# GpSimd's share of a fused RNN and LSTM step: in-place state add, and fp16 halves made per group of four steps

## The diff under test

GpSimd adds the state to X in place, with one operation a step where there were four (an fp32 sum into a buffer, the sum again in fp16, the low part, and a copy into X). The fp16 halves are made for four steps at once: in the first step of a group the high parts of the group before (one operation for each C), in the second the low parts. The projections `fig_x` and `o_x` each wait for the low parts of the groups that they read, in place of waits for whole blocks, and VectorE's and ScalarE's waits follow the in-place sum.

```diff
--- before.py
+++ after.py
@@ -97,7 +97,6 @@
         rf = sb("rf", [P, 2, C, B], F32)
         rz = sb("rz", [P, C, B], F32)
         oz = sb("oz", [P, C, B], F32)
-        x1s = sb("x1s", [P, 2, C, B], F32)
         LH = sb("LH", [P, 2, 2, C, B], F16)
         tfig = sb("tfig", [P, 6, B], F32)
         to = sb("to", [P, C * B], F32)
@@ -424,22 +423,27 @@
             def rnn_step(blk, r):
                 n = blk * U + r
                 slot = r % 2
-                x = X[:, :, :, bass.ds(blk * U + r, 1)].rearrange("p c b o -> p (c b o)")
-                h = rf[:, slot].rearrange("p c b -> p (c b)")
-                x1 = x1s[:, slot].rearrange("p c b -> p (c b)")
+                x = X[:, :, :, blk * U + r]
                 pool.wait_ge(s["a_rh"], n + 1)
                 nc.gpsimd.tensor_tensor(RH[:, slot, LO], rf[:, slot], RH[:, slot, HI], ALU.subtract
                                         ).then_inc(s["p_rlo"], 1)
-                nc.gpsimd.tensor_tensor(x1, x, h, ALU.add).then_inc(s["p_x1"], 1)
-                xs = XS[:, (r // G) % 2]
-                nc.gpsimd.tensor_tensor(xs[:, HI, :, r % G, :],
-                                        X[:, :, :, bass.ds(blk * U + r, 1)].rearrange("p c b o -> p c (b o)"),
-                                        rf[:, slot], ALU.add).then_inc(s["p_x1h"], 1)
-                pool.wait_ge(s["p_x1"], 2 * n + 1)
-                pool.wait_ge(s["p_x1h"], n + 1)
-                nc.gpsimd.tensor_tensor(xs[:, LO, :, r % G, :], x1s[:, slot], xs[:, HI, :, r % G, :],
-                                        ALU.subtract).then_inc(s["p_x1l"], 1)
-                nc.gpsimd.tensor_copy(x, x1).then_inc(s["p_x1"], 1)
+                nc.gpsimd.tensor_tensor(x, x, rf[:, slot], ALU.add).then_inc(s["p_x1"], 1)
+                if n >= H and n % H < 2:
+                    split_x1(n // H - 1, n % H)
+
+            def split_x1(k, part_):
+
+                xs = XS[:, k * H // G % 2]
+                at = slice(k * H % G, k * H % G + H)
+                pool.wait_ge(s["p_x1"], H * k + H)
+                for c in range(C):
+                    x = X[:, c, :, k * H:(k + 1) * H].rearrange("p b t -> p t b")
+                    if part_ == HI:
+                        nc.gpsimd.tensor_copy(xs[:, HI, c, at, :], x).then_inc(s["p_x1h"], 1)
+                    else:
+                        pool.wait_ge(s["p_x1h"], C * k + c + 1)
+                        nc.gpsimd.tensor_tensor(xs[:, LO, c, at, :], x, xs[:, HI, c, at, :], ALU.subtract
+                                                ).then_inc(s["p_x1l"], 1)
 
             pool.wait_ge(s["a_xr"], 1)
             nc.gpsimd.tensor_tensor(XR[:, LO, 0], X[:, 0, :, 0:U].rearrange("p b t -> p t b"),
@@ -456,6 +460,8 @@
             for it in range(NB - 1):
                 for r in range(U):
                     rnn_step(it + 1, r)
+            for part_ in (HI, LO):
+                split_x1(T // H - 1, part_)
 
             pool.wait_ge(s["v_oh"], 1)
             TT = nc.gpsimd.tensor_tensor
@@ -557,7 +563,7 @@
                     z = rz[:]
                     act.wait_ge(s["v_rz"], n + 1 - PAIR_FROM * U)
                 if not isinstance(n, int) or n >= 2:
-                    act.wait_ge(s["p_x1h"], n - 1)
+                    act.wait_ge(s["p_x1"], n - 1)
                 nc.scalar.activation(rf[:, r % 2], z, ACT.Tanh, scale=1 / S_RNN)
                 nc.scalar.activation(RH[:, r % 2, HI], z, ACT.Tanh, scale=1 / S_RNN).then_inc(s["a_rh"], 1)
 
@@ -907,7 +913,7 @@
                 V.tensor_tensor(hl, h2[:], hh, ALU.subtract).then_inc(s["v_hl"], 1)
                 if rnn and u % G == 0:
                     rnn_sum(n + U)
-                dve.wait_ge(s["p_x1"], n * 2 + 2)
+                dve.wait_ge(s["p_x1"], n + 1)
                 V.scalar_tensor_tensor(x, h2[:], 0.5, x, ALU.mult, ALU.add).then_inc(s["v_x2"], 1)
 
             dve.wait_ge(s["v_x"], 4)
@@ -1437,14 +1443,18 @@
             def fig_x(turn, i):
 
                 part_ = turn % (U // H)
-                if i == 0 and turn >= 2:
-                    pe.wait_ge(s["a_fig_seed"], turn - 1)
+                if i == 0:
+                    pe.wait_ge(s["p_x1l"], C * (turn + 1))
+                    if turn >= 2:
+                        pe.wait_ge(s["a_fig_seed"], turn - 1)
                 lstm_x(FIG[part_ % 2], i, FIG_TILES[i], part_ * H // G, slice(part_ * H % G, part_ * H % G + H),
                        turn < 2)
 
             def o_x(turn, i):
-                if i == 0 and turn >= 2:
-                    pe.wait_ge(s["a_o_seed"], turn - 1)
+                if i == 0:
+                    pe.wait_ge(s["p_x1l"], C * (turn + 1) * G // H)
+                    if turn >= 2:
+                        pe.wait_ge(s["a_o_seed"], turn - 1)
                 lstm_x(OB[turn % 2], i, O_TILES[i], turn % 2, slice(0, G), turn < 2)
 
             pe.wait_ge(s["v_wlo"], N_RNN)
@@ -1459,11 +1469,9 @@
                     transpose_x(1, r - X_STEPS[0])
                 if r >= FIG_STEP:
                     if r == FIG_STEP:
-                        pe.wait_ge(s["p_x1l"], H)
                         pe.wait_ge(s["v_wlo"], N_RNN + N_LSTM // 2)
                         pe.wait_ge(s["v_const"], 6)
                     fig_x(0, r - FIG_STEP)
-            pe.wait_ge(s["p_x1l"], U)
             for i in range(C):
                 o_x(0, i)
             pe.wait_ge(s["v_wlo"], LSTM_SPLIT)
@@ -1518,12 +1526,8 @@
                                 shared_hidden(it - 1, m, halves)
                             else:
                                 shared_down(it - 1, m, halves)
-                    if u == 0:
-                        pe.wait_ge(s["p_x1l"], it * U + U)
                     part_ = (u // H + 1) % (U // H)
                     if part_ > 0 or not last:
-                        if u == U - H:
-                            pe.wait_ge(s["p_x1l"], it * U + (U + G))
                         for i in ((0, 1), (2,), (3, 4), (5,))[u % H]:
                             fig_x(it * (U // H) + u // H + 1, i)
                     if u in O_STEPS:
```

## The program it belongs to

```python
def rnn(x, h0, Wx, Wh, b):
    xW = einsum('ntd,dh->tnh', x, Wx) + b
    step = lambda h, xw_t: (tanh(h @ Wh + xw_t),) * 2
    return swapaxes(scan(step, h0, xW)[1], 0, 1)

def lstm(x, h0, Wx, Wh, b):
    x_proj = einsum('ntd,df->ntf', x, Wx) + b
    def step(carry, xp_t):
        prev_h, prev_c = carry
        i, f, o, g = split(xp_t + prev_h @ Wh, 4)
        next_c = sigmoid(f) * prev_c + sigmoid(i) * tanh(g)
        next_h = sigmoid(o) * tanh(next_c)
        return (next_h, next_c), next_h
    return swapaxes(scan(step, (h0, 0), swapaxes(x_proj, 0, 1))[1], 0, 1)

x = x + rnn(x, cond_1024, ...)      # x1: what the change makes in another way
x = x + lstm(x, cond_1024, ...)
x = x + experts(x, cond_1024, ...) + shared(x)
x = x + adapter(x, cond_1024, ...)
```

## Baseline

| | |
|---|---|
| time, median of 3 (lowest to highest) | 1120.87 us (1120.48 to 1120.98) |
| span of the profiled execution | 1121.8 us |
| TensorE busy (PE) | 1084.2 us, 97% |
| TensorE weight load (PEld) | 984.9 us, 88% |
| VectorE (DVE) | 809.2 us, 72% |
| ScalarE (ACT) | 588.7 us, 52% |
| GpSimd (POOL) | 398.2 us, 35% |

### Profiler output for the unedited kernel

The page is one execution under the profiler, slowest core; times in us unless marked ns, Lnnn a source line. Parts: engine busy times, 40 slices in busy tenths (PEclk is TensorE's granted clock), DMA queues, the critical chain, the costliest instruction groups (busy, mean ns, idle before and its releaser), DMA issues. The chain is left out here.

```text
span 1121.8 us, 55238 instructions
## 1 busy us (share of the span) xinstructions
PE 1084.2 (97%) x21946; PEld 984.9 (88%) x21946; DVE 809.2 (72%) x3458; ACT 588.7 (52%) x2147; POOL 398.2 (35%) x1373
## 2 busy tenths in 40 slices
PE   6789999999999999999999999899999999999998
PEld 5779999999999999999999987688888888888877
DVE  6567777777777777777777776786666666676697
ACT  4355666666665666566566553433333333334486
POOL 3645555545555555555555430290000000000041
PEclk9758999999999999999999999899999999999999
DMA  8312202101101200000001110000000000000022
GB/s 257 88 32 60 61 23 60 60 24 59 60 25 58 60 23 23 14 23 24 13 4 26 15 15 14 2 2 1 2 2 2 1 2 2 1 4 2 4 89 81
DMA packets 54918, 36.94 MB, mean 33 GB/s; under 512 B 25560, under 2 KB 53514, under 8 KB 54668
## 3 DMA queue, kind: packets, MB, share of 16 engines
q1 hardware_dynamic: 54060, 33.12, 10.4%
q10 hardware_dynamic: 608, 0.30, 0.1%
HBM read 28.42 MB, written 4.98 MB: 30 GB/s over the span
## 5 line engine op out<-in xcount | busy, mean ns | idle before, releaser
L605 ACT ACTIVATE gel<-bank,seq 128x256 f32<-128x256 f32 x256 | 121.7, 475 | 214.6 <-PE bank L1247 210.9
L1245 PE MATMUL bank<-XHL,WE 128*128 128x256 f16 x768 | 210.2, 274 | 7.3 <-DVE XHL L836 3.5
L1245 PE MATMUL bank<-GH,WE 128*128 128x256 f16 x768 | 209.6, 273 | 1.5 <-DVE GH L862 0.9
L1247 PE MATMUL bank<-XHL,WE 128*128 128x256 f16 x768 | 210.1, 274 | 0.0
L1246 PE MATMUL bank<-XHL,WE 128*128 128x256 f16 x768 | 210.0, 273 | 0.0
L1247 PE MATMUL bank<-GH,WE 128*128 128x256 f16 x768 | 209.7, 273 | 0.0
L1246 PE MATMUL bank<-GH,WE 128*128 128x256 f16 x768 | 209.6, 273 | 0.0
L1357 PE MATMUL bank<-LH,seq 128*128 128x16 f16 x6144 | 194.8, 170 | 9.5 <-DVE LH L902 9.1
L1357 PEld LDWEIGHTS bank<-LH,seq 128*128 128x128 f16 x6144 | 171.7, 96 | 28.4 <-DVE LH L902 13.4
L1247 PE MATMUL bank<-seq 128*128 128x64 f16 (+2 forms) x1088 | 164.9, 208 | 0.0
L1246 PE MATMUL bank<-seq 128*128 128x64 f16 (+2 forms) x1088 | 163.6, 208 | 0.0
(11 more groups left out here) (211 smaller groups left out, 2776.4 us busy)
## 6 DMA issues: line engine op xcount, KB each, us to landing
stage<-in_L_cond_ew SPq DMA_DIRECT2D x64, 128.0 KB, 2.2
stage<-in_L_cond_W SPq DMA_DIRECT2D x32, 256.0 KB, 3.6
XHL<-in_x SPq DMA_DIRECT2D x8, 512.0 KB, 9.2
out<-WE SPq DMA_DIRECT2D x16, 256.0 KB, 2.1
stage<-in_L_cond_sw SPq DMA_DIRECT2D x2, 1024.0 KB, 5.3
scratch<-rows SPq DMA_DIRECT2D x96, 8.0 KB, 2.3
stage<-in_L_cond_Wx SPq DMA_DIRECT2D x1, 1024.0 KB, 9.4
stage<-in_L_cond_Wh SPq DMA_DIRECT2D x1, 1024.0 KB, 11.5
```

Source lines behind the costliest of these rows:

```text
L605: nc.scalar.activation(gel[:, m % 2, :], banks[m % len(banks)][:, 0:256], ACT.Gelu_apprx_tanh, scale=scale, bias=bias).then_inc(s["a_g"], 1)
L1245: MM(out_, w(HI), x(HI), start=start, stop=False, skip_group_check=True)
L1247: return MM(out_, w(HI), x(LO), start=False, stop=stop, skip_group_check=True)
```

## Expected

TensorE was taken as full from about 100 us, with GpSimd holding it only in the RNN's first block. The sum was 1120.9 - 3.0 (queue) - 1.5 (dropped wait) + 0.5 (clock) = 1116.9 us, range 1113.5 to 1120.0.

## Measured

Change in run time: -0.37%.

The changed kernel takes 1117.42 us (1116.88 to 1118.80, five runs) against 1120.98 us for the kernel before on the same chip (1120.48 to 1122.87). The ratio is 0.9963, with a 95% interval of 0.9950 to 0.9975: faster, by 3.6 us between the medians and by 4.1 us by the ratio. Timed again beside other kernels it gave 1117.98 us against 1122.51 us, 4.5 us less, a ratio of 0.9962 (0.9947 to 0.9977).

What follows compares the result with a forecast made beforehand.

Steps and rivals of the forecast that it cites:

- TensorE is full from about 100 us on, so nothing comes from there: Later stretch: TensorE is 29.99 us busy of 30 at full clock, so less GpSimd work was expected to gain nothing.
- The queue gives 3.0 us: RNN's first block: TensorE's 5.1 us of waits for L431, behind four older operations, would shrink, saving 3.0 us.
- The dropped wait gives 1.5 us: End of RNN's first block: TensorE's 1.53 us wait for the sixteenth step's low part would go, counted as 1.5 us.
- The reason given: First block's end: the LSTM weights' last split would end before the projection, so 1.5 us was counted for the dropped wait.
- The clock gives back 0.5 us: Filled steps of the next block might begin at half clock if full clock returned no earlier; 0.5 us taken off.

## Afterwards

### Why the prediction held, and where a step of it missed

**The main cause.** The RNN's first block runs alone, and there GpSimd's queue held up the RNN's own loop. Each step needs one short GpSimd operation, the state's low part, and it stood behind four operations of the step before. Before, the tanh of the fourth step ended at 23.99 us and that operation began at 24.84; after, the gap was 0.08 us. The block fell from 22.33 to 18.63 us, of which 3.4 us are the queue's. With the new GpSimd work in the first block alone, and the five operations of before in the other fifteen, all of the gain was there (ratios of 0.9946 and 0.9951 against 0.9963 and 0.9962 for the whole change). With the new work everywhere but in the first block, the block took 21.42 us and the kernel 0.9991 of before, the same as with only TensorE's waits changed (0.9988). The second, smaller part of the gain is the wait that was dropped at the block's end, 1.7 us in the traces.

**"TensorE is full from about 100 us on, so nothing comes from there": right, as far as the times show.** No gain came from the later blocks. The new work may have cost something there: the fifteen blocks took 610.55 us against 609.75 us, as means of four executions each, but without the last of them, which varies by 1 us by itself, one execution with the old work lies among those with the new. In time, the kernel with the new work everywhere took 1117.98 us and that with it in the first block alone 1116.87 us side by side, with intervals that overlap; and with the old work in the first block, 1120.89 us with the new work behind it and 1120.96 us without. The prediction had no term for it.

**"The queue gives 3.0 us": right in mechanism, a little small.** It was taken as 5.1 us of waits less 0.2 us for each of ten. Measured: 3.7 us between the two traces, and 1.7 us of waits stay, in five waits. Not all of the 3.7 us is the change's. The ninth step, in which TensorE projects the inputs of the next eight RNN steps, takes what the clock makes of it: 1.69 to 1.70 us in the three executions with a granted clock of 1.00 over it, 2.21, 2.27 and 2.44 us at means of 0.75, 0.73 and 0.68, and 2.73 us at 0.57, with the old work and with the new. (The trace of the kernel before shows 1.00 there and 2.73 us; but the 128-column matmuls of that step take 0.31 us each in it, as at 0.50 elsewhere, and not the 0.22 us of 1.00, so its clock record for this stretch is doubtful.) Without that step the block took 19.60, 19.56 and 19.73 us with the old work and 16.19 to 16.29 us in five executions with the new, so the queue was worth 3.4 us. The saving isn't spread evenly over the sixteen steps. The fifth step fell from 1.93 to 0.98 us, but the twelfth rose from 1.18 to 1.50, behind the low parts of a group, and the sixth and the eighth stayed at 1.25 us, since TensorE transposes the next block's inputs there (four in 1.09 us, at a granted clock of 0.50; later in the block four take 0.64 us):

```profile
24.53 0.25 PE L1338 MATMUL bank<-RH,seq 128*128 128x16 f16 x4
24.64 1.09 PE L1277 MATMUL bank<-idf,XHL 128*128 128x128 f32 x4
```

**"The dropped wait gives 1.5 us": right.** The way from the RNN's sixteenth tanh to the LSTM's first gates fell from 4.45 to 2.73 us. With only TensorE's waits changed it was 2.74 us, and the time 1.1 us less. With the wait put back on top of the new work it was 4.70 us, and the ratio went from 0.9963 to 0.9979. The reason given also holds: the last split of the LSTM's weights was over before the projection was, except in one execution at full clock, where the LSTM's first matmuls waited 0.20 us for it and the way was 2.17 us.

**"The clock gives back 0.5 us": this term did not come true.** The prediction feared that the full clock would return at the same time as before, so that an LSTM that starts earlier meets more steps at half clock. It returned with the LSTM instead. The granted clock rose from 0.50 (the level of 1.2 GHz) to 1.00 at 90.0 us before and at 82.3 us after, in both cases 0.3 us ahead of the LSTM's second block, and that block took 41.42 and 41.37 us. (In five other executions it rose between 0.3 us ahead of that block's start and 0.8 us behind it.) The LSTM started 5.4 us earlier, counted from the RNN's start, and its first block took 42.94 us against 43.36, no longer than before. What the prediction feared was seen once in eight executions: with the new work in the first block alone, the clock rose 2.6 us behind the start of the second block, and that block took 41.85 us where the seven others took 41.33 to 41.42.

**The sum.** The queue and the wait make 5.1 us by the traces, where the prediction had 4.5, and the 0.5 us that it took off again didn't come. Both errors make its 4.0 us too small against the traces. That the sum still lies within the measured 3.6 to 4.5 us is in part luck, since the times fell short of the 5.1 us. What they fell short by isn't shown to have a cause: the two ratios' intervals run from 2.6 to 5.9 us, and equal stretches differ between executions too (0.77 us in the experts and the adapter, which the change doesn't touch, and 1.0 us in the LSTM's last block). Whether the new work in the later blocks takes part of it back is open.

**Beside VectorE.** GpSimd's low part takes 0.25 us by itself, and 0.53 us at 41.54 us of the kernel before, where VectorE ran a two-input operation from 41.43 to 42.01. The Trainium skill, "SBUF — State Buffer", section "SBUF: two separate sides", says that VectorE's operations with two inputs in SBUF and GpSimd's operations that read it take a shared pair of ports in turns, each for a whole instruction. These rows agree that one holds up the other, but GpSimd's operation ended at 42.07, 0.06 us behind VectorE's, and not its own 0.25 us behind, so they don't show that it is for the whole instruction. The rival that this contention, and not the queue, made the gain is bounded in the same way: the low part's mean fell from 335 to 287 ns in the first block, 0.8 us over sixteen steps, and VectorE's weight splits there didn't get faster (455 and 467 ns).

### What to carry to other kernels

An engine that is 35% busy can still hold up a loop: look where its one operation inside the recurrence stands behind work that nobody waits for yet, and at the stretch in which no other work covers the wait. Make a wait ask for the data that is read next and not for the block that it lies in; here that was worth 1.1 us by itself and some 1.8 us on top of the other change (1.7 and 2.0 us in the traces). And ask where such a change pays: the first block's share carried all of the gain, and the other fifteen added none. When two traces are compared, look at the clock first: one step of the first block takes 1.69 or 2.73 us by it, a difference of a quarter of what the change gave.

### What the hardware showed that was not expected

The VectorE operation that multiplies the LSTM's i and g took 201 to 203 ns in the four executions with the new GpSimd work in the later blocks and 185 to 189 ns in the four without. Fewer GpSimd operations, in groups of longer ones (from 130 to 400 us of the traces the low parts of a group took 407 ns each, where the four operations of a step that they replace took 247 to 369), don't have to mean less disturbance for VectorE. Its whole busy time rose from 809.2 to 818.1 us between the two traces, with 119 us less GpSimd work. That rise doesn't go with the new work alone: with the wait at the first block's end put back on top of it, VectorE was busy for 811.2 us, as with the old work (811.7 us with only TensorE's waits changed). The difference lies in the operation that adds the LSTM's state to X (228 ns there from 130 to 640 us, 257 ns in the changed kernel, 229 ns before), and why is not known.
